# Two depthwise taps on TensorE instead of three, and the offset check as a summed ScalarE activation

### Which function is being tuned?

```python
x = x + _L0_conv_ref(_gn(x), ...)
x = x + _L1_conv_ref(_gn(x), ...)
...
v = (xh @ vp_w.T + vp_b).reshape(n, h, w, c)
dw = jax.lax.conv_general_dilated(om_in, dw_w, (1, 1), ((1, 1), (1, 1)), feature_group_count=c, ...)
dw = dw + dw_b[None, :, None, None]
om = (omf @ om_w.T + om_b).reshape(n, h, w, -1)[..., :G * P * 3]
offset = om[..., :2 * P].reshape(n, h, w, G * 2 * P)
mask = om[..., 2 * P:3 * P].reshape(n, h, w, G * P)
out = _dcn_core(v, offset, mask)          # bilinear samples at tap + offset, times mask, summed over the taps
out = out.reshape(n, L, c) @ op_w.T + op_b
```

### Which lines change?

The third depthwise tap (k = 2) of every 4 rows moves from TensorE to VectorE, where the 7 remaining taps are split 3 and 4. The running check on VectorE (a minimum over the middle hat) goes, and ScalarE instead writes Relu(|offset| - 1) to a spare tile with a sum into one column of `over`; the end of the kernel asks whether a sum is above 0. The step orders of all five engines are new (VectorE's is shown), with GpSimd's list no longer a band ahead and the queue's list four instead of three, and the queue's engine has added `sem_inc` between waits.

```diff
-NTAP = 3
+NTAP = 2
...
-POOL_AHEAD = 1
-SP_AHEAD = 3
+POOL_AHEAD = 0
+SP_AHEAD = 4
...
             def load_turned(t, *_):
                 wait(sp, dw_ready, NQ * t)
+                sp.sem_inc(v_asked, 1)
                 sp.dma_start(z[:, :, 1:1 + H], ...).then_inc(z_in, 16)
...
                 nc.scalar.activation(dst[1], src, ACT.Abs).then_inc(act_own, 1)
                 nc.scalar.activation(dst[0], src, ACT.Relu, scale=-1.0)
                 nc.scalar.activation(dst[2], src, ACT.Relu)
-                act.wait_ge(act_own, n)
+                act.wait_ge(act_own, 2 * n - 1)
+                nc.scalar.activation(spare[:, :, :], dst[1], ACT.Relu, bias=minus_one, accum_out=over[:, bass.ds(NCH * t + c, 1)]).then_inc(act_own, 1)
+                act.wait_ge(act_own, 2 * n)
                 nc.scalar.activation(dst[1], dst[1], ACT.Relu, scale=-1.0, bias=one).then_inc(hat_ready, 1)
...
-                q, ky = divmod(i, 2)
-                ky += 1
+                q, part = divmod(i, 2)
...
-                if ky == 1:
+                if part == 0:
                     dve.wait_ge(taps_ready, NQ * t + q + 1)
-                for kx in range(3):
-                    k = 3 * ky + kx
+                for k in ((2, 3, 4), (5, 6, 7, 8))[part]:
+                    ky, kx = divmod(k, 3)
...
                 dve.wait_ge(hat_ready, NCH * t + c + 1)
                 h = hat[:, c % 2]
-                low = lows[:, bass.ds(NCH * t + c, 1), :].rearrange("p a r -> p (a r)")
-                own.did(nc.vector.tensor_reduce(low, h[:, :, 1].rearrange("p r a n -> p r (a n)"), axis=AX.X, op=ALU.min))
-                own.wait()
...
-            ORDER = [(masked, 1, 2), (scale, 2, 1), (scale, 3, 1), (products, 1, 2), (masked, 2, 2), (depthwise, 4, 2), (final, 1, 0),
-                     (depthwise, 5, 2), (final, 2, 0), (products, 2, 2), (depthwise, 6, 2), (final, 3, 0), (bias, 2, 1), (masked, 3, 2),
-                     (depthwise, 7, 2), (products, 3, 2), (masked, 4, 2), (bias, 3, 1), (columns, 0, 3), (products, 4, 2), (masked, 5, 2),
-                     (products, 5, 2), (scale, 0, 2), (scale, 1, 2), (depthwise, 0, 3), (masked, 6, 2), (final, 0, 1), (depthwise, 1, 3),
-                     (products, 6, 2), (bias, 0, 2), (masked, 7, 2), (depthwise, 2, 3), (depthwise, 3, 3), (products, 7, 2), (masked, 0, 3),
-                     (products, 0, 3), (bias, 1, 2)]
+            ORDER = [(products, 6, 1), (scale, 2, 1), (masked, 7, 1), (bias, 1, 1), (products, 7, 1), (columns, 0, 3), (depthwise, 2, 2),
+                     (depthwise, 3, 2), (scale, 3, 1), (masked, 0, 2), (masked, 1, 2), (products, 0, 2), (final, 1, 0), (depthwise, 4, 2),
+                     (final, 2, 0), (depthwise, 5, 2), (bias, 2, 1), (final, 3, 0), (products, 1, 2), (masked, 2, 2), (bias, 3, 1),
+                     (depthwise, 6, 2), (products, 2, 2), (depthwise, 7, 2), (masked, 3, 2), (products, 3, 2), (masked, 4, 2),
+                     (scale, 0, 2), (products, 4, 2), (masked, 5, 2), (products, 5, 2), (scale, 1, 2), (final, 0, 1), (bias, 0, 2),
+                     (depthwise, 0, 3), (masked, 6, 2), (depthwise, 1, 3)]
```

More of the change, by code:

```diff
@@ L155, in deform_block @@
         op_t = sb("op_t", [128, C])
-        eps = sb("eps", [128, 3])
+        eps = sb("eps", [128, 4])
         three = sb("three", [3 * BC, BC], BF16)
@@ L179, in deform_block @@
         hat = sb("hat", [128, 2, CR, 3, 2, P9 * G])
-        lows = sb("lows", [128, NT * NCH, CR])
+        over = sb("over", [128, NT * NCH])
+        spare = sb("spare", [128, CR, 2 * P9 * G])
         T = sb("T", [128, 2, CR, 3, P9, 3 * G])
@@ L421, in store @@
                 sp.wait_ge(out_ready, NO * t + s + 1)
+                sp.sem_inc(v_asked, 1)
                 strip = out[bass.ds(t, 1)].rearrange("a p s n -> (a p) s n")[:, s, :]
                 sp.dma_start(strip, ob[:, s % 2, :]).then_inc(out_dma[s % 2], 16)
[L426 to L429, removed]
+            ORDER = [(write_values, 0, 2), (load_values, 7, 1), (write_values, 1, 2), (load_values, 0, 2), (load_values, 1, 2),
+                     (store, 3, 0), (store, 0, 1), (load_weights, 0, 2), (store, 1, 1), (load_weights, 1, 2), (write_values, 2, 2),
+                     (load_values, 2, 2), (write_values, 3, 2), (load_values, 3, 2), (load, 0, 3), (load_turned, 0, 4), (load_values, 4, 2),
+                     (store, 2, 1), (load_values, 5, 2), (load_values, 6, 2)]
             def band(t):
@@ L560, in _ @@
             PER = NCH * (3 + 5)
-            ORDER = [(window, 5, 0), (shift, 1, 0), (window, 6, 0), (window, 7, 0), (shift, 2, 0), (window, 0, 1), (window, 1, 1),
-                     (shift, 3, 0), (window, 2, 1), (window, 3, 1), (window, 4, 1), (shift, 0, 1)]
+            ORDER = [(window, 0, 0), (window, 1, 0), (window, 2, 0), (window, 3, 0), (shift, 0, 0), (window, 4, 0), (shift, 1, 0),
+                     (window, 5, 0), (window, 6, 0), (window, 7, 0), (shift, 2, 0), (shift, 3, 0)]
             def band(t, own):
@@ L598, in _ @@
         def _(act):
-            one, den_eps, gn_eps = eps[:, 1:2], eps[:, 2:3], eps[:, 0:1]
+            one, den_eps, gn_eps, minus_one = eps[:, 1:2], eps[:, 2:3], eps[:, 0:1], eps[:, 3:4]
             act.wait_ge(prep, 4)
@@ L761, in _ @@
             act.wait_ge(tab_ready, 1)
[L763 to L767, removed]
+            ORDER = [(weights_t, 6, 1), (evict, 6, 0), (evict, 7, 0), (weights_t, 7, 1), (load_lower, 0, 1), (load_lower, 1, 1),
+                     (load_lower, 2, 1), (load_lower, 3, 1), (hats, 2, 2), (residual, 0, 1), (evict, 0, 1), (evict, 1, 1), (hats, 3, 2),
+                     (weights_t, 0, 2), (hats, 4, 2), (evict, 2, 1), (weights_t, 1, 2), (hats, 5, 2), (turned, 0, 3), (evict, 3, 1),
+                     (weights_t, 2, 2), (hats, 6, 2), (turned, 1, 3), (evict, 4, 1), (turned, 2, 3), (weights_t, 3, 2), (hats, 7, 2),
+                     (turned, 3, 3), (weights_t, 4, 2), (hats, 0, 3), (weights_t, 5, 2), (evict, 5, 1), (hats, 1, 3)]
             def band(t):
@@ L913, in project @@
                 mm.then_inc(proj_ready, 1)
[L916 to L921, removed]
+            ORDER = [(apply, 5, 0), (offsets, 7, 1), (values, 1, 1), (project, 1, 0), (transposed, 4, 1), (taps, 1, 2), (offsets, 0, 2),
+                     (offsets, 1, 2), (transposed, 5, 1), (apply, 6, 0), (transposed, 6, 1), (apply, 7, 0), (transposed, 7, 1),
+                     (taps, 2, 2), (values, 2, 1), (project, 2, 0), (project, 3, 0), (offsets, 2, 2), (taps, 3, 2), (transposed, 0, 2),
+                     (values, 3, 1), (offsets, 3, 2), (offsets, 4, 2), (apply, 0, 1), (apply, 1, 1), (apply, 2, 1), (project, 0, 1),
+                     (transposed, 1, 2), (offsets, 5, 2), (apply, 3, 1), (transposed, 2, 2), (apply, 4, 1), (offsets, 6, 2), (values, 0, 2),
+                     (taps, 0, 3), (transposed, 3, 2)]
             def band(t):
@@ L953, in _ @@
         def _(dve):
-            for i, (ap, value) in enumerate(((eps[:, 0:1], GN_EPS), (eps[:, 1:2], 1.0), (eps[:, 2:3], DEN_EPS), (lows[:, :, :].rearrange("p n r -> p (n r)"), 1.0))):
+            for i, (ap, value) in enumerate(((eps[:, 0:1], GN_EPS), (eps[:, 1:2], 1.0), (eps[:, 2:3], DEN_EPS), (eps[:, 3:4], -1.0))):
                 nc.vector.memset(ap, value).then_inc(prep, 1)
@@ L1268, in _ @@
             dve.wait_ge(prep, 6)
-            PER = NQ * (P9 - NTAP - 1) + NCH
-            ORDER = [(masked, 1, 2), (scale, 2, 1), (scale, 3, 1), (products, 1, 2), (masked, 2, 2), (depthwise, 4, 2), (final, 1, 0),
-                     (depthwise, 5, 2), (final, 2, 0), (products, 2, 2), (depthwise, 6, 2), (final, 3, 0), (bias, 2, 1), (masked, 3, 2),
-                     (depthwise, 7, 2), (products, 3, 2), (masked, 4, 2), (bias, 3, 1), (columns, 0, 3), (products, 4, 2), (masked, 5, 2),
-                     (products, 5, 2), (scale, 0, 2), (scale, 1, 2), (depthwise, 0, 3), (masked, 6, 2), (final, 0, 1), (depthwise, 1, 3),
-                     (products, 6, 2), (bias, 0, 2), (masked, 7, 2), (depthwise, 2, 3), (depthwise, 3, 3), (products, 7, 2), (masked, 0, 3),
-                     (products, 0, 3), (bias, 1, 2)]
+            PER = NQ * (P9 - NTAP - 1)
+            ORDER = [(products, 6, 1), (scale, 2, 1), (masked, 7, 1), (bias, 1, 1), (products, 7, 1), (columns, 0, 3), (depthwise, 2, 2),
[4 more added lines that the diff above has]
+                     (depthwise, 0, 3), (masked, 6, 2), (depthwise, 1, 3)]
             def band(t, own):
@@ L1294, in _ @@
             dve.wait_ge(vec_own, PER * NT)
-            nc.vector.tensor_reduce(flag[:, 0:1], lows[:, :, :].rearrange("p n r -> p (n r)"), axis=AX.X, op=ALU.min).then_inc(flag_mm, 1)
+            dve.wait_ge(hat_ready, NCH * NT)
+            nc.vector.tensor_reduce(flag[:, 0:1], over[:, :], axis=AX.X, op=ALU.max).then_inc(flag_mm, 1)
             dve.wait_ge(flag_mm, 2)
-            nc.vector.tensor_reduce(flag[0:1, 1:2], bank[0][0:1, 0:128], axis=AX.X, op=ALU.min).then_inc(flag_mm, 1)
```

(3 more changed lines are left out.)

### What does the profiler show before the change?

The page is one execution under the profiler, slowest core; times in us unless marked ns, Lnnn a source line. Parts: engine busy times, 40 slices in busy tenths (PEclk is TensorE's granted clock), DMA queues, the critical chain, the costliest instruction groups (busy, mean ns, idle before and its releaser), DMA issues.

```text
span 2899.9 us, 68301 instructions
## 1 busy us (share of the span) xinstructions
PE 2176.8 (75%) x21747; PEld 1321.3 (46%) x21747; DVE 2366.3 (82%) x3417; ACT 1488.8 (51%) x2938; POOL 1632.3 (56%) x2725
## 2 busy tenths in 40 slices
PE   0065664554654688899888998899989999899887
PEld 0011121121211355566566665666566666566565
DVE  9886979998787788788887887888887888788782
ACT  0174744445573345555455554555465655555452
POOL 0073933333766465666666566666666665666663
PEclk9977877776776799999999999999999999999999
DMA  9301043310000167765767567665776567665766
GB/s 354 132 1 42 0 183 116 116 58 0 26 0 0 35 157 184 192 176 157 187 177 200 155 167 183 195 181 161 178 189 196 164 173 186 190 174 158 190 183 176
DMA packets 310279, 412.67 MB, mean 142 GB/s; under 512 B 29508, under 2 KB 244040, under 8 KB 297928
## 3 DMA queue, kind: packets, MB, share of 16 engines
q1 hardware_dynamic: 236488, 378.33, 43.6%
q10 hardware_dynamic: 73728, 33.59, 6.8%
HBM read 267.88 MB, written 76.81 MB: 119 GB/s over the span
## 4 chain that ended last, share of the span: by engine, by line
PE 27%; DMA 14%; DVE 13%; SPq 7%; issue 6%; ACT 2%; POOL 2%; DVEq 0%; POOLq 0%; ACTq 0%
PE strip L869 9%; DMA out<-ob 6%; PE strip L901 6%; PE strip L912 5%; DMA z<-in_xz 5%; DVE strip L1227 5%; SPq L388 4%; DVE T L1251 3%; DMA V<-values 3%; PE bank L888 2%; PE bank L880 2%; SPq L407 2%; ACT z L739 1%; PE omb L861 1%; DVE vrow L1259 1%
## 5 line engine op out<-in xcount | busy, mean ns | idle before, releaser
L1227 DVE SCALAR_TENSOR_TENSOR strip<-z,dw,strip 128x512 f32<-128x512 f32 x640 | 482.8, 754 | 139.3 <-PE strip L869 124.1
L901 PE MATMUL strip<-A,V 120*32 120x64 f32 x16384 | 533.9, 299 | 62.8 <-DMA V<-values 47.8
L901 PEld LDWEIGHTS strip<-A,V 120*32 120x32 f32 x16384 | 471.6, 129 | 109.8 <-ACT O L759 44.1
L1251 DVE TENSOR_TENSOR T<-hat 128x648 f32<-128x648 f32 x512 | 493.3, 1004 | 15.3 <-POOL Wb L551 11.6
L530 POOL TENSOR_TENSOR T<-T 128x144 f32<-128x144 f32 x256 | 145.6, 569 | 549.2 <-DVE T L1251 549.2
L869 PE MATMUL strip<-z,dwd 128*128 128x512 f32 x768 | 373.4, 624 | 30.8 <-ACT z L739 17.8
L704 ACT ACTIVATE hat<-omb 128x288 f32<-128x288 f32 x256 | 103.1, 403 | 503.4 <-issue 175.9
L500 POOL TENSOR_TENSOR WT<-V,A 128x512 f32<-128x512 f32 x128 | 163.4, 1278 | 298.7 <-DVE V L1075 298.7
L739 ACT ACTIVATE z<-z,zab 128x128 f32<-128x128 f32 x576 | 234.9, 488 | 144.8 <-DMA z<-in_xz 136.3
L912 PE MATMUL strip<-O,op 128*128 128x512 f32 x512 | 263.0, 639 | 51.0 <-DVE ob L1266 50.3
L861 PE MATMUL omb<-om_t,dwb 128*128 128x216 f32 x1024 | 259.8, 377 | 0.0
(11 more groups left out here) (174 smaller groups left out, 4112.4 us busy)
## 6 DMA issues: line engine op xcount, KB each, us to landing
V<-values SPq DMA_DIRECT2D x256, 480.0 KB
A<-in_xb SPq DMA_DIRECT2D x64, 1024.0 KB, 6.8
z<-in_xz SPq DMA_DIRECT2D x32, 1152.0 KB, 8.3
xn<-in_xp SPq DMA_DIRECT2D x32, 1024.0 KB, 9.2
values<-vrow SPq DMA_DIRECT2D x128, 256.0 KB
A<-WT ACTq DMA_DIRECT2D x512, 64.0 KB, 5.8
A<-WT SPq DMA_DIRECT2D x512, 64.0 KB, 5.7
out<-ob SPq DMA_DIRECT2D x128, 256.0 KB, 6.4
```

The source lines that it names most:

```text
L901: mm = nc.tensor.matmul(av_ps[32 * j:32 * j + 32, s % SG, n * 64:(n + 1) * 64], V[0:IN, v0 + 32 * j:v0 + 32 * j + 32], A_p[0:IN, :, :, j, ...
L1227: own.did_as(nc.vector.scalar_tensor_tensor(out=acc, in0=src, scalar=dw[:, k:k + 1], in1=acc, op0=ALU.mult, op1=ALU.add), "depthwise")
L1251: ins = nc.vector.tensor_tensor(dst, y, x, ALU.mult)
```

### What were the times without the change?

| | before |
|---|---|
| median of 3 runs (lowest to highest) | 2901.54 us (2894.8 to 2907.01) |
| the profiled execution: its time, its span | 2901.83 us, 2899.9 us |
| busy TensorE (PE) / its weight loads (PEld) | 2176.8 us (75%) / 1321.3 us (46%) |
| busy VectorE (DVE) | 2366.3 us (82%) |
| busy ScalarE (ACT) | 1488.8 us (51%) |
| busy GpSimd (POOL) | 1632.3 us (56%) |
| share of the chain of waits: PE, DMA, DVE | 27%, 14%, 13% |

### What did the forecast say?

The prediction took TensorE to bound each band. Its 3.7 us saving, counted at some 60% (about 2.2 us) over about 29 bands, gave 64 us off, so 2838 us, between 2780 and 2900.

### Did it help?

Faster: a run takes 1.2% less time than it did.

The changed kernel takes 2864.89 us (median of 4 runs, 2862.65 to 2874.16) against 2902.59 us before. The ratio is 0.9879, 95% interval 0.9849 to 0.991: faster by 1.2%, 37.7 us, or 1.2 us for each of the 32 bands. The profiled execution has a span of 2862.4 us.

A forecast was written before the change was run, and what follows sets the result against it.

The forecast's parts named there:

- Direction, and faster by over 0.5%: Whole kernel: predicted 2838 us, between 2780 and 2900; chance 0.78 of being faster by over 0.5%.
- TensorE falls to about 50.0 us a band, by 0.93 us a group of taps or 3.7 us a band: TensorE's depthwise taps: three take 2.80 us a group; one fewer saves 3.7 us of the band's 53.7 busy us.
- TensorE bounds it: Band loop: TensorE, busy 53.7 of 59.3 us and idle only 5.6 us a band, was taken to set the pace.
- The check counted only as half a microsecond net on VectorE: VectorE, per band: four added taps cost 3.0 us, eight removed reductions save 3.5 us, so 0.5 us less in all.
- The latency from offsets to mask stays even: Path from offsets to mask: unchanged latency, since the new activation stands where the reduction stood.
- ScalarE rises by 4.3 us to about 37, far from the bound: ScalarE, per band: eight added activations at 0.542 us each add 4.3 us to 32.6 busy us.
- VectorE falls to 48.0 us: VectorE's busy time a band: from 48.5 to 48.0 us, with taps added and reductions removed.
- 60% of 3.7 us arrives, 2.2 us a band over 29 bands, 64 us: Whole kernel: only some 60% of TensorE's saving was expected, as two engines run close and unshortened transfers share the waits.
- The strongest way to end slower, transfers and waits pace the band and the saved tap buys nothing: Band loop: ScalarE's 4.3 us delays evictions and copies, a band takes 0.8 us more, about 2925 us; slower had chance 0.12.

### Why was the prediction right in direction and too large in size?

The main cause of the gain is that VectorE was rid of its check, in step with one more thing. In no combination was there a gain with the check still on VectorE: the new orders alone took 2900.8 us, the tap alone in the old orders 2917.2, tap and new orders together 2907.0, against about 2902. With the check on ScalarE, tap and check in the old orders took 2875.7 us, the check in the new orders 2868.2, and the full change 2864.9. The check alone in the old orders was not enough, 2904.7 us: VectorE's freed time became waiting for TensorE's taps (97.9 us of 1300, 71.9 before) and for ScalarE's hats (42.5 us). The chain of waits gives a reason: in the kernel before it passes through only one of a band's eight reductions, 0.47 us of 3.5, and with the check moved it passes at that place through ScalarE's hats and the new activation, 0.52 us. The new orders are not needed for most of the gain, since check and tap in the old orders have the ratio 0.9882 and the full change 0.9879 (28 and 38 us by the medians). They do let the check's move pay by itself; why it pays there, or in the old orders together with the tap, is shown by the times alone, and the mechanism stays open.

Point by point:

- *Direction, and faster by over 0.5%*: right. Forecast 2838 us, between 2780 and 2900; measured 2864.9.
- *TensorE falls to about 50.0 us a band, by 0.93 us a group of taps or 3.7 us a band*: the total is right, 49.8 us, but in part by luck. The tap's move by itself took off 2.4 us a band in the old orders (1176.9 to 1119.2 busy us in 1300, a band lasting 59.3 and 59.6 us) and 2.5 in the new ones (1162.5 to 1110.9, with 58.6 and 58.4 us). The new orders alone took it from 53.6 to about 52.4 us, and the forecast counted nothing for them.
- *"TensorE bounds it"*: this step failed. It was read from 53.7 busy us of a 59.3 us band. If it held, the tap alone would have gained; that kernel was 0.55% slower. In the bands of the kernel before, TensorE's five longest lines are 35% of the chain of waits, and the load of `z` and the store of the output another 20%. TensorE and VectorE feed each other inside one band (taps to depthwise to offsets to products), in fixed lists, and with 3.0 us more on VectorE each was left idle about 180 of 1300 us, waiting for the others.
- *The check counted only as half a microsecond net on VectorE*: mis-weighed. The 3.5 us of reductions were put against the tap's 3.0 us as a wash, and TensorE's 3.7 us taken for the gain. The runs show the opposite reading: the check's leaving is what makes room for the tap.
- *The latency from offsets to mask stays even*: not borne out. With the check alone moved, VectorE's idle time ahead of the mask went from 6 to 42.5 us in 22 bands, 1.7 us a band. The new activation takes 0.553 us, and behind it comes an instruction of 0.217 us that reads the accumulator out; the reduction that it replaces took 0.443 us. How much of that idle time is this longer path, and how much is VectorE coming earlier to the same point, the runs do not part.
- *ScalarE rises by 4.3 us to about 37, far from the bound*: right, 37.5 us.
- *VectorE falls to 48.0 us*: it came to 49.1. The four scalings of a band by `alpha` grew from 0.686 to 0.962 us each, 1.1 us a band.
- *60% of 3.7 us arrives, 2.2 us a band over 29 bands, 64 us*: mis-sized. 37.7 us arrived. (All of the 3.7 us over 29 bands would be 107 us, so 2794 us and not the forecast's 2790; nothing hangs on it.) The reason offered, two engines close to each other and transfers on the chain, was right in kind. The transfer that counted was a load of values that the new order places behind the 2.1 MB of `xn` and `z`: it landed 10.13 us after its issue began, and TensorE waited 72.4 us for it in 22 bands, 3.3 us a band; the forecast had taken such a load as unchanged, at 5.5 us. With that load alone put ahead of the other two, the kernel took 2842.8 us. That is within 5 us of the forecast, by luck, as the 60% came from no row. Putting the third tap back then cost 26 us, where it costs 3 us, no more than the noise, in the changed kernel. So the tap's saving was real, and was lost to this wait.
- *The strongest way to end slower, transfers and waits pace the band and the saved tap buys nothing*: half of it came true. In the new orders the saved tap did buy nothing, but the check's removal had already paid.

### What carries over to other kernels?

When two engines hand work back and forth in fixed lists, work moved from the busier to the other need be no saving, and work taken off the less busy one may be what makes the move pay: try the parts in all combinations, because neither part need show anything alone. A busy share of 90% does not say that an engine bounds the loop; ask what the trade costs its partner, and how much of the moved work lies on the chain of waits (0.5 us of the check's 3.5 here). After new orders look for one long wait that comes once per loop, and see what stands just ahead of that transfer in its queue: moving one small load ahead of two large ones was worth 22 us here, more than half of the whole change.

### What did the runs show of the hardware that was not expected?

Issuing a load on a queue took 4.73 us, against 0.89 us, when it came right behind loads of 1024 and 1152 KB; with the order changed, a store in that place took 6.96 us instead of 0.38. It is so in every band: 3.3 to 4.9 us for the load in 23 bands of the changed kernel. In the kernel before the load of `xn` stands right behind that of `z`, and its issue took 2.5 to 4.2 us in 23 bands, against 0.40 in the changed kernel:

```profile
2054.15 0.59 SPq L369 DMA_DIRECT2D z<-in_xz  x1
2055.64 3.02 SPq L374 DMA_DIRECT2D xn<-in_xp  x1
```

So the stall was there before; the new order put it on a transfer for which TensorE waits. In the timelines the issuing engine does nothing else meanwhile, so everything behind it in the list is late too.

VectorE's product of `xn` and `alpha` depends on what GpSimd does at that moment. This is that line in the kernel before, and then in the changed kernel (durations in ns, minimum, median, maximum):

```profile
L1205 DVE TENSOR_TENSOR xn<-xn,alpha x88: 681/684/694, 1409.9 to 2678.9; 128x512 f32<-128x512 f32 x88
```

```profile
L1212 DVE TENSOR_TENSOR xn<-xn,alpha x89: 683/937/1421, 1407.4 to 2693.2; 128x512 f32<-128x512 f32 x89
```

The timeline of the changed kernel has instructions of both engines longer where they overlap: this product at 0.98 us, and GpSimd's additions under it at 0.97 and 1.12 us, where they took 0.50 and 0.83 us at 2024 us. Each of the three began while a two-input instruction of the other engine ran. Where the product began first, at 1407.38 us, it kept 0.69 us, and the GpSimd addition that began 0.16 us after it took 0.87 us.

```profile
2024.11 0.50 POOL L537 TENSOR_TENSOR T<-T 128x144 f32<-128x144 f32 x1
2024.68 0.83 POOL L539 TENSOR_TENSOR T<-T 128x288 f32<-128x288 f32 x1
...
2039.05 0.97 POOL L537 TENSOR_TENSOR T<-T 128x144 f32<-128x144 f32 x1
2039.59 0.98 DVE L1212 TENSOR_TENSOR xn<-xn,alpha 128x512 f32<-128x512 f32 x1
2040.11 1.12 POOL L539 TENSOR_TENSOR T<-T 128x288 f32<-128x288 f32 x1
2040.50 0.68 DVE L1269 TENSOR_TENSOR ob<-strip,res 128x512 f32<-128x512 f32 x1
```

The last line is of the same operation and size with one operand in PSUM, beside the same GpSimd instruction, and it keeps its length; its mean over the stretch is 0.686 us, 0.689 before. The Trainium skill, SBUF — State Buffer, section Who interferes with whom, says that a VectorE instruction with two SBUF inputs contends with a GpSimd instruction that reads SBUF, and that one with at most one SBUF input, outside the 2-port modes, does not. The trace agrees in both. It was the new order that brought these instructions together: in the old orders with both tap and check moved, this product's median stayed at 0.693 us, while the new orders alone raised its mean from 0.686 to 0.806 us.
